# Attention over 16 batches: the engine loop written out, waits on constants in place of registers

### What is the reference?

```python
def xattn(encoded, decoded, ...):        # per batch: 256 queries, 256 keys
    q = decoded @ Wq.T + bq; k = encoded @ Wk.T + bk; v = encoded @ Wv.T + bv
    qk = einsum('bhqd,bhkd->bhqk', q, k)  # 16 heads; nan -> -inf
    z = einsum('bhqk,bhkd->bhqd', softmax(qk), v)
    y = z.reshape(B, Sq, D) + decoded
    return layernorm(y) * gamma + beta
x = x + xattn(ctx_1024, layernorm(x), ...)
x = x + ffn(layernorm(x), ...)            # 8 experts, gelu, gates cut at the k-th logit
```

### What does the change do?

`over_batches` now writes out all batches from -2 to 18 in Python for every engine, so that `b` is always an integer: every wait compares with a constant, and every address is one. No loop register is left in the attention. The extra semaphore increment `alone`, which stood between waits on SP, POOL and ACT, is taken out of the attention, with its semaphores. The order of the work on each engine, the tiles and `SCORE_BANK` stay. The experts' part, with its own loops, is not touched.

```diff
-    sp_passed, pool_passed, act_passed, dve_passed = sem("attention_sp_passed"), ...
...
-    def over_batches(eng, body):
-        def end(b):
+    def over_batches(body):
+        for b in range(FIRST, LAST + 1):
             body(b, lambda k: 0 <= b + k < B)
-        for b in range(FIRST, 4):
-            end(b)
-        with eng.Fori(4, B - 2) as b:
-            body(b, lambda k: True)
-        for b in range(B - 2, LAST + 1):
-            end(b)
...
         def stack(n, h):
             wait(sp, qk_lo_ready, 2 * n + h + 1)
-            alone(sp, sp_passed)
             wait(sp, s_full, head(n - 1, h, UH))
...                      # alone() goes in the same way at 20 other places on SP, POOL, ACT
-        over_batches(sp, body)
+        over_batches(body)      # and so for pool, act, dve and pe
```

More of the change, by code:

```diff
@@ L65, in sem @@
         return ctx.enter_context(nc.semaphore(name))
-    sp_passed, pool_passed, act_passed, dve_passed = sem("attention_sp_passed"), sem("attention_pool_passed"), sem("attention_act_passed"), sem("attention_dve_passed")
     w_hi = {n: sb(f"w{n}_hi", [P, KC, D], F32R) for n in "qkv"}
@@ L277, in after @@
                 pool.wait_ge(root_done, first + k)
-                alone(pool, pool_passed)
             pool.tensor_tensor(spread[:, norms], stats[:, norms, :, 1], stats[:, norms, :, 4], ALU.subtract).then_inc(root_done, 1)
@@ L358, in body @@
                 wait(pool, v_full, n + 1)
-                alone(pool, pool_passed)
                 pool.tensor_copy(ctx_hi[:], ctx_raw[:]).then_inc(ctx_hi_done, 1)
                 wait(pool, ctx_hi_done, n2 + 1)
-                alone(pool, pool_passed)
                 pool.tensor_tensor(ctx_lo[:], ctx_raw[:], ctx_hi[:].bitcast(F32), ALU.subtract).then_inc(ctx_ready, 1)
-        over_batches(pool, body)
+        over_batches(body)
     @block.scalar
@@ L411, in residual @@
             wait(act, v_ready, cap(p + 2, B))
-            alone(act, act_passed)
             for i in range(TB):
@@ L461, in body @@
                 wait(act, x2T_full, p2 + 1)
-                alone(act, act_passed)
                 act.activation(x2T_hi[:, :, col(p2 * S, S)], turn, ACT.Copy).then_inc(x2T_hi_ready, 1)
-        over_batches(act, body)
+        over_batches(body)
     @block.vector
@@ L575, in body @@
                 dve.tensor_tensor(x2T_lo[:, :, batch], turn, x2T_hi[:, :, batch].bitcast(F32), ALU.subtract).then_inc(x2T_lo_ready, 1)
-        over_batches(dve, body)
+        over_batches(body)
     @block.tensor
@@ L709, in body @@
                         attend(b, h, 0)
-        over_batches(pe, body)
+        over_batches(body)
 def experts(nc, ctx, io, keep):
```

### Where does the old version spend its time?

One profiled execution on the slowest core, in us unless ns is written; L12 is line 12 of the kernel. 1 busy time (PEld: TensorE's weight loads), 2 busy tenths in 40 slices (PEclk: granted clock), 3 DMA queues, 4 the chain that ended last, 5 costly groups with the idle time before them and its releaser, 6 DMA issues.

```text
span 1963.2 us, 37196 instructions
## 1 busy us (share of the span) xinstructions
PE 1855.1 (94%) x12939; PEld 1650.9 (84%) x12939; DVE 1151.7 (59%) x2280; ACT 689.3 (35%) x1301; POOL 391.3 (20%) x683
## 2 busy tenths in 40 slices
PE   3999988995799999999999999999999999999998
PEld 3777777774688899999999999999999999999997
DVE  4999999995676654444444454444444444444444
ACT  2777777774322222222222222222222222222222
POOL 4456556555000301101100110011011001100000
PEclk9999999997899999999999999999999999999999
DMA  4676767763000100000010001001000100000000
GB/s 86 90 104 95 104 94 94 99 86 74 4 1 1 59 29 0 26 18 2 0 43 1 0 0 44 1 0 43 1 1 0 43 1 1 0 1 12 21 21 33
DMA packets 75833, 65.26 MB, mean 33 GB/s; under 512 B 38138, under 2 KB 67172, under 8 KB 73700
## 3 DMA queue, kind: packets, MB, share of 16 engines
q1 hardware_dynamic: 75748, 64.13, 18.2%
HBM read 30.46 MB, written 8.39 MB: 20 GB/s over the span
## 4 chain that ended last, share of the span: by engine, by line
PE 72%; DVE 1%; ACT 0%; issue 0%; DVEq 0%; ACTq 0%
PE psum L1036 36%; PE psum L1023 36%; DVE stage L979 0%; DVE h_lo L927 0%; ACT h_raw L859 0%; PE psum L1063 0%; DVE h_hi L925 0%; PE psum L1083 0%; DVE x L935 0%; DVE w_lo L899 0%; ACT w_hi L851 0%; PE psum L1073 0%; DVE bit L973 0%; DVE x L1001 0%; DVE tried L975 0%
## 5 line engine op out<-in xcount | busy, mean ns | idle before, releaser
L859 ACT ACTIVATE h_raw<-psum,b 128x512 f32<-128x512 f32 x512 | 351.8, 687 | 1085.9 <-PE psum L1023 1085.9
L925 DVE CAST h_hi<-h_raw 128x512 fp32r<-128x512 f32 x512 | 223.1, 436 | 692.0 <-ACT h_raw L859 688.9
L1036 PE MATMUL psum<-w_hi,h_hi 128*128 128x256 f32 x2048 | 575.7, 281 | 1.9 <-DVE h_lo L927 1.9
L1036 PE MATMUL psum<-w_hi,h_lo 128*128 128x256 f32 x2048 | 575.0, 281 | 0.0
L1036 PE MATMUL psum<-w_lo,h_hi 128*128 128x256 f32 x2048 | 574.6, 281 | 0.0
L1023 PE MATMUL psum<-x2T_hi,w_hi 128*128 (+1 forms) x1024 | 409.4, 400 | 4.9 <-DVE w_lo L899 4.9
L1036 PEld LDWEIGHTS psum<-w_lo,h_hi 128*128 128x128 f32 x2048 | 390.7, 191 | 19.0
L1036 PEld LDWEIGHTS psum<-w_hi,h_hi 128*128 128x128 f32 x2048 | 384.4, 188 | 26.0 <-DVE h_lo L927 3.9
L1023 PE MATMUL psum<-x2T_lo,w_hi 128*128 (+1 forms) x1024 | 405.2, 396 | 0.0
L1023 PE MATMUL psum<-x2T_hi,w_lo 128*128 (+1 forms) x1024 | 399.0, 390 | 0.0
L1036 PEld LDWEIGHTS psum<-w_hi,h_lo 128*128 128x128 f32 x2048 | 384.4, 188 | 0.0
(11 more groups left out here) (159 smaller groups left out, 1476.8 us busy)
## 6 DMA issues: line engine op xcount, KB each, us to landing
qk_stk<-qk_hi SPq DMA_DIRECT2D x32, 256.0 KB, 4.7
qk_stk<-qk_hi SPq DMA_DIRECT2D x64, 128.0 KB, 5.8
qk_stk<-qk_lo SPq DMA_DIRECT2D x64, 128.0 KB, 6.1
stage<-in_w1T SPq DMA_DIRECT2D x8, 1024.0 KB, 5.0
stage<-in_w2T SPq DMA_DIRECT2D x8, 1024.0 KB, 7.0
x<-in_x SPq DMA_DIRECT2D x16, 256.0 KB, 2.7
ctx_raw<-in_ctxT SPq DMA_DIRECT2D x16, 256.0 KB, 3.4
z_rows<-z SPq DMA_DIRECT2D x32, 128.0 KB, 3.2
```

The source lines that it names most:

```text
L859: act.activation(h_raw[j % 2][:], h_bank[j % HB], ACT.Gelu_apprx_tanh, bias=b1_now[s][:, j:j + 1]).then_inc(gelu_done, 1)
L925: dve.tensor_copy(h_hi[j % HN][:], h_raw[j % 2][:]).then_inc(h_hi_done, 1)
L1036: last = pe.matmul(y_bank[y][:, c, :], a[j % HN][:, tok], m[s][:, j, :], start=(j == 0 and i == 0 and c % 2 == 0), stop=(j == JC - 1 and i ...
```

### How long did it take before?

| what | value |
|---|---|
| median of three runs | 1965.42 us (1964.4 to 1966.37) |
| the profiled execution's own time | 1965.03 us |
| its span in the profile | 1963.2 us |
| PE busy, share of the span | 1855.1 us, 94% |
| DVE busy | 1151.7 us, 59% |
| ACT busy | 689.3 us, 35% |
| POOL busy | 391.3 us, 20% |
| instructions, whole span | 37196 |

### Faster or slower?

The edit hardly moved the run time (-0.27%).

The changed kernel takes 1959.72 us (median of eight runs, 1958.29 to 1964.61) beside 1965.51 us for the kernel before (eight runs, 1964.4 to 1967.69): a ratio of 0.9973, 95% interval 0.9963 to 0.9982, or 5.8 us faster. The forecast was 1965.1 us with no change as the likeliest case.

The account below looks back on a forecast made before the run. The prediction took VectorE to set the pace in the attention and subtracted a likely 0.3 us for the loop from 1965.4 us, with nothing for increments or experts: 1965.1 us, between 1962.0 and 1968.0.

Parts of the forecast that it names:

- The extra increments lie on engines that VectorE doesn't wait for: Attention: increments on SP, POOL and ACT cost nothing, as VectorE waits only for turned probabilities, alike in both forms.
- The loop's price: Attention batches: loop, registers and entry cost at most 0.08 us a batch, at most 0.8 us for ten, likelier 0.3.
- its batch 2 to batch 3: Attention: period between first-half reciprocals at 140.30 and 167.28 us, 26.98 us, taken as both batches written out.
- The smaller 0.3 us: Attention loop: likelier gain over ten batches, below the at most 0.8 us, since part of the difference is a copy.
- a copy said to be missing in the first period: Attention, batch 2: no logits to copy, a short copy more in later batches, part of the 0.08 us a batch.
- The experts' part stays: Experts' stage after the attention: claimed to stay as before, with no term for it in the sum.
- The rival named in the prediction, code fetched beside busy queues: Ten attention batches: instruction fetch starves TensorE or VectorE 0.5 us each, about 1970 us; slower by over 0.2%: chance 0.09.

### Why was the prediction wrong?

The kernel became 5.8 us faster (1965.51 to 1959.72 us); the prediction was no change, 1965.1 us, with 0.3 us or at most 0.8 us for the loop and nothing for the increments.

**The main cause.** The gain is the loop's and the increments', about half each, and both were priced too low. With only the loop undone and every increment kept, the kernel took 1963.44 us, 2.9 us less than the 1966.34 us of the kernel before in the runs beside it (ratio 0.9986, interval 0.9977 to 0.9995). With everything written out, taking the increments out on GpSimd as well gave 2.8 us more (1963.41 us with GpSimd's alone kept, ratio 0.9981, interval 0.9972 to 0.9990; 1960.61 us with GpSimd's alone out, 0.9967, 0.9956 to 0.9979); those on SyncE and ScalarE were worth nothing that the runs show. With the loop kept and the increments taken out only outside it, the kernel took 1963.8 us, 2.5 us less than the same 1966.34 us (0.9977 to 0.9995). Of where these microseconds go the traces show a part: 1.5 us in GpSimd's chains, 0.5 to 0.8 us in the loop's batches and 1.5 us of TensorE's clock in the last batch, which no run ties to either half.

**"The extra increments lie on engines that VectorE doesn't wait for": the step that failed.** It was read from steady batches, where VectorE waits three times for the turned probabilities, 1.5 to 1.6 us in both forms. In the last batch no next batch fills the time. There VectorE waited 0.32 us for an addition on GpSimd before and not after, though the addition's start is not shown to hang on the increments; GpSimd's roots stand ahead of ScalarE's `xhat2` and so of exponentials; and TensorE waited 0.99 and 2.28 us before, 0.67 and 1.86 us after. An increment delays the next step by 0.10 us where that step waits for the one just ahead. From the addition to the end of the chain it took GpSimd 4.30 to 4.33 us in four traces with its increments there and 3.99 to 4.03 us in four without (eight kernels were traced: before, after and six variants). In the norms behind the last batch the same comparison gives 16.65 to 16.87 against 15.51 to 15.56 us. So the increments on GpSimd cost about 1.5 us in these two places, where the prediction had nothing.

**The loop's price: a bound that came out by luck, and a cost that it couldn't see.** The prediction compared a batch that it took for written out, 26.98 us, with batches in the loop, 27.06 us. The first of these periods, its batch 2 to batch 3, ran from batch 3 to batch 4 when the reciprocals are counted from the first, so thirteen of its sixteen heads were in the loop's first turn: it was no comparison of the two forms. It held no step from one turn to the next, though, and that step is where the cost sits. From a batch's first reciprocal to its second, across that step, it took 12.19 to 12.21 us in the three traced kernels with the loop and 12.13 to 12.16 us in the five without, and the rest of the period was alike. Ten batches took 270.47 to 270.59 us with the loop and 269.76 to 270.01 us without, so 0.5 to 0.8 us. The smaller 0.3 us rested on a copy said to be missing in the first period; written out, that period takes 26.97 us and the ten behind it 26.98 us in the mean, so there is no such part. And the 2.9 us for the loop undone alone are more than this: its trace has 0.63 us in the ten batches and 1.35 us in the experts, which the edit doesn't touch.

**TensorE's clock, which the prediction didn't have.** After its two waits in the last batch the granted clock fell to 0.50 (1.2 GHz) from 464 to 466 us before, and stayed at 1.00 (2.4 GHz) in that batch after; four transposes took 1.05 us instead of 0.60. From the first matmul behind the longer wait to the last multiplication with `v` it took 5.83 to 6.05 us in the four traces with the fall and 4.43 or 4.44 us in the four without, so about 1.5 us of the 2.28 us gained between batch 14 and the last reciprocal are the clock's. The rest is GpSimd's shorter chain, 0.30 us, and an earlier start of its addition, 0.35 us. With useless transposes in the waits of the kernel before, the clock stayed up and the kernel took 1962.26 us beside 1966.92, ratio 0.9979 (0.9970 to 0.9988). The Trainium skill, "TensorE: Matmul & The Clock Gate", section "What's actually happening", puts it so: "the default state is throttled, and activity releases the throttle"; the trace agrees, with 0.50 behind the waits and 1.00 where they were filled. That the increments cause the fall is not shown. It came behind waits of 0.71 and 1.87 us with the loop kept and no increment outside it, and behind 1.30 and 1.96 us with no increment on GpSimd; it did not come behind 0.67 and 1.86 us in the changed kernel, nor behind 0.59 and 1.05 us with GpSimd's increments kept. These waits also follow GpSimd's addition, which needs the rows of `z` back by DMA and started 16.72 to 18.70 us behind the reciprocal of batch 14 in the eight traces.

**"The experts' part stays": its work did, its time didn't.** VectorE's subtraction for `h_lo` takes 0.69 us where GpSimd rests and mostly 0.98 or 1.67 us beside GpSimd's work on the next weights. Three of 1.67 us fell into that stretch before, one after, and the experts took 1460.15 and 1459.5 us. In eight traces they took 1458.7 to 1459.5 us with one such subtraction of 1.67 us (four kernels) or 1460.2 to 1460.8 us with three (four kernels). The Trainium skill, "SBUF — State Buffer", section "Who interferes with whom", says that a VectorE instruction with two SBUF inputs contends with a GpSimd instruction that reads SBUF; the trace agrees, as this subtraction and the cast are such a pair.

**The rival named in the prediction, code fetched beside busy queues, did not come.** The instruction queues went from 0.87 and 0.26 MB to 1.15 and 0.37 MB, and VectorE's waits for the turned probabilities in a steady batch stayed at three, 1.5 us. The Trainium skill, "Runtime: NRT & Kernel Launch", section "Instruction fetch mechanics", has straight code streamed ahead with its cost mostly hidden; the trace agrees, with 269.76 us for ten batches without a loop.

**What stays open.** Some 2.3 us of the loop's 2.9 us and 1.3 us of the 2.8 us for GpSimd's increments have no place in the traces that belongs to them. Filling TensorE's waits gave 4.7 us without either half of the change, three times what the clock costs in the trace, and on top of the filling the change was worth only 1.33 us (1962.26 against 1960.93 us) though the attention ended 3.8 us earlier. Which of the two patterns the experts fall into accounts for about 1.4 us of such differences in the traces; whether it belongs to a kernel or to one execution was not settled, as each kernel has one trace. The 0.74 us ahead of the first heads can't be given to the increments either: the changed kernel and the same one with the last batch's waits filled have the same work up to there, and their first reciprocals stand at 62.79 and 61.75 us.

### What carries over to other kernels?

Read a change that touches every stage at its ends too: a cost that hides in the steady batches, behind the busiest engine, counts in full where a pipeline fills and drains, 1.5 us on GpSimd's chains here. When two stretches are compared as two forms of the same work, count the batches from the first one, so that each stretch holds the form that it stands for. A wait of TensorE can cost twice, once as the wait and once as the lower clock behind it; where two kernels differ by a few microseconds, compare the granted clock of the stretch first. And a shift of a microsecond may change which instructions of VectorE and GpSimd meet later, so a sum of parts needs a margin for that (1.4 us here).

### What did the runs show of the hardware?

An increment of a semaphore between two dependent steps of GpSimd costs 0.10 us. A loop of ten batches with computed waits on five engines cost 0.5 to 0.8 us in its own batches, of 27 us each, and the cost sat at the step from one turn to the next. A 128x512 subtraction of VectorE with two operands in SBUF took 0.69 us where GpSimd rested and up to 1.67 us beside its work. And TensorE's clock fell behind waits of 0.99 and 2.28 us with 0.66 us of work between them; the fall cost about 1.5 us.
